# A re-planned instruction order, and softmax row sums accumulated in the PSUM score bank

### What is the reference?

```python
sim = jnp.einsum('bhnd,bhmd->bhnm', q, k) * DH ** (-0.5)
a = jax.nn.softmax(sim, axis=-1)
o = jnp.einsum('bhnm,bhmd->bhnd', a, v)
o = o.transpose(0, 2, 1, 3).reshape(xq.shape[0], xq.shape[1], MID)
return o @ wo + bo
```

### Which lines change?

`accum_out` of the exps no longer goes to an SBUF tile: the sum of each head is written to the first column of that head's scores in the same PSUM bank. The reciprocal reads the four sums from there, and it, no longer the exp, is the step that empties the bank. The tile `sums` is gone.

```diff
-        add(ACTE, f"exp{g}", 1.372, (DVE, f"max{g}"), empties=f"S{g}")
-        add(DVE, f"rcp{g}", 0.08, (ACTE, f"exp{g}"))
+        add(ACTE, f"exp{g}", 1.26, (DVE, f"max{g}"))
+        add(DVE, f"rcp{g}", 0.084, (ACTE, f"exp{g}"), empties=f"S{g}")
...
-                                                    bias=negmax[p][:, h:h + 1], accum_out=sums[p][:, h:h + 1])
+                                                    bias=negmax[p][:, h:h + 1], accum_out=bank(u, j * N, j * N + 1))
...
-                    unit = UNIT[b, s, f"S{g}"]
-                    by, count = EMPTY[unit]
-                    if fresh(dve, done[by], count):
-                        dve.wait_ge(done[by], count)
-                    hs = slice(T4 * g, T4 * g + T4)
-                    nc.vector.reciprocal(rinv[p][:, hs], sums[p][:, hs]).then_inc(done[DVE], 1)
+                    u = UNIT[b, s, f"S{g}"]
+                    count = DONE[ACTE, f"exp{g}", b, s]
+                    if fresh(dve, done[ACTE], count):
+                        dve.wait_ge(done[ACTE], count)
+                    row_sums = bank(u).rearrange("p (h m) -> p h m", h=T4)[:, :, 0]
+                    nc.vector.reciprocal(rinv[p][:, T4 * g:T4 * g + T4], row_sums).then_inc(done[DVE], 1)
```

The rest of the diff is the plan. The cost tables have new numbers; ranks and bank reserves are given per step and layer instead of per step and kind of layer; and a table `NUDGE` adds to the ranks of single samples and layers, anew for each 300 steps laid out. The start of a step is worked out with a wait per engine, a second wait, and a charge for both leaving and entering a layout of TensorE's array:

```diff
-def switch(old, new):
-    if old == new:
-        return 0.05 if old == "col64" else 0
-    return LEAVE_TILED.get(old, 0) or ENTER_TILED.get(new, 0)
+def switch(old, new, key):
+    return 0.0 if old == new else LEAVE[old] + ENTER["turned" if is_transpose(key) else new]
...
-    rank = {key: way[key] - AGE * key[3] + FAVOUR.get(kind_of(key), 0) + TURN[key[3]] for key in cost}
+    stable = {key: way[key] - AGE * key[3] + FAVOUR.get(kind_of(key)[:2], {}).get(key[2], 0) + TURN[key[3]] for key in cost}
...
+        if len(end) % STRETCH == 0:
+            nudges = NUDGE.get(len(end) // STRETCH, {})
+            rank = {key: stable[key] + nudges.get(key[2:], (0, 0, 0))[CLASS[key[0]]] for key in cost}
...
+            able += switch(array, tiling[key], key)
+            if t > able and sum(waits[f] > covered[e, f] for f in waits) > 1:
+                t += SECOND_WAIT
+        elif e == ACTE and table_for[key] not in (None, table):
+            able += TABLE_LOAD
+        start = max(able, t, arrival(key))
+        if port[key] and e == DVE and pool_from <= start - 0.06 < pool_to:
+            start = pool_to + PORT_SWITCH
```

More of the change, by code:

```diff
@@ L42 @@
 PE, DVE, ACTE, POOL = ENGINES = "TensorE", "VectorE", "ScalarE", "GpSimd"
[L45 to L48, removed]
+WAIT = {PE: 0.323, DVE: 0.128, ACTE: 0.142, POOL: 0.118}
+SECOND_WAIT = 0.062
+TABLE_LOAD = 1.283
 PORT_SWITCH = 0.04
-FIRST_STEP = 5.0
-WINDOW, PHASE, IDLE_BELOW, BUSY_FROM, HALVED = 3.413, 1.0, 0.4, 0.8, 1.95
-ENTER_TILED = {"row32": 0.094, "row64": 0.094, "col32": 0.12, "col64": 0.1}
@@ L55 @@
[L55 to L63, removed]
-FAVOUR = {
[L67 to L82, removed]
@@ L85 @@
-KEEP = {
[L86 to L92, removed]
+WINDOW, PHASE, IDLE_BELOW, BUSY_FROM, HALVED = 3.413, 0.9, 0.4, 0.8, 1.95
@@ new lines @@
+ENTER = {"col64": 0.131, "col32": 0.137, "row64": 0.179, "row32": 0.179, "whole": 0.166, "turned": 0.12}
+LEAVE = {"whole": 0.03, "row32": 0.0, "col32": 0.0, "col64": 0.02, "row64": 0.02}
+AGE = 15.469017005200767
+TURN = [28.7217284682698, 5.9762387720388, -10.422915494800689, 8.94691073027411, -13.742448683909416, 15.877555248778378, -16.921420282417127, 18.356938666793617, 9.057799006613848, 4.079985256926373, -34.61133505363347, -5.670754923178546, -30.265147387513807, 26.300050628045817, -0.677934196589011, 32.346829976080876]
@@ new lines @@
+KEEP = {
+    (PE, "D"): {8: 2}, (PE, "FOLD"): {10: 1, 4: 1}, (PE, "G"): {9: 4}, (PE, "K"): {0: 1, 1: 1, 6: 2, 7: 1},
+    (PE, "KV"): {3: 2, 4: 2}, (PE, "MODA"): {0: 1}, (PE, "MODB"): {0: 2}, (PE, "MX"): {10: 4, 4: 2, 9: 1},
+    (PE, "O"): {0: 1, 1: 1, 6: 2, 7: 1}, (PE, "PJ"): {1: 1, 10: 3, 3: 2, 7: 1, 9: 2},
+    (PE, "PT"): {0: 1, 10: 2, 4: 2, 6: 1, 7: 3, 9: 3}, (PE, "Q"): {0: 1, 3: 2, 4: 4, 6: 1, 7: 3}, (PE, "RS"): {9: 3},
+    (PE, "S"): {0: 1, 10: 2, 3: 2, 4: 3, 6: 2, 7: 1, 9: 3}, (PE, "T"): {1: 1, 10: 3, 4: 3, 5: 1, 6: 1, 7: 1, 9: 2},
+    (PE, "U0"): {2: 3, 8: 2}, (PE, "U1"): {11: 2, 8: 1}, (PE, "V"): {0: 2, 1: 3, 7: 2, 9: 2}}
@@ L95 @@
+DISLIKE = {"whole": 0.0, "row32": 0.0, "row64": 0.0, "col32": 0.0, "col64": 0.0}
+STRETCH = 300
+CLASS = {PE: 0, DVE: 1, POOL: 1, ACTE: 2}
+NUDGE = {
[121 rows of a table added]
 GROUP = {"Q0": 0, "K0": 1, "Q1": 2, "K1": 3}
@@ L108, in steps_of @@
     if (b, s) == (0, 0):
-        for part, products, sums in (("MODA", 0.45, 1.3), ("MODB", 4.4, 3.6)):
+        for part, products, sums in (("MODA", 0.45, 1.384), ("MODB", 4.5, 4.4)):
             add(PE, part, products, fills=(part,))
@@ L112, in steps_of @@
     before = [(DVE, "sum", b - 1, s)] if b else [(DVE, "sum", LAST, s - STREAMS)] if s >= STREAMS else []
-    add(DVE, "stats", 0.2 if b else 0.4, *before)
-    add(DVE, "aggr", 0.275 if b else 0.4, (DVE, "stats"))
-    add(POOL, "power", 0.52 if b else 0.61, (DVE, "aggr"))
+    add(DVE, "stats", 0.202 if b else 0.4, *before)
+    add(DVE, "aggr", 0.279 if b else 0.4, (DVE, "stats"))
+    add(POOL, "power", 0.51 if b else 0.66, (DVE, "aggr"))
     if b == 0:
-        add(POOL, "xb", 0.41, (DVE, "stats"))
+        add(POOL, "xb", 0.418, (DVE, "stats"))
     elif b == L3_CROSS:
-        add(POOL, "gb", 0.41, (DVE, "sum", L3_SELF - 1, s), (DVE, "G", L3_SELF, 0))
-        add(POOL, "xb", 0.41, (POOL, "gb"), *before)
+        add(POOL, "gb", 0.424, (DVE, "sum", L3_SELF - 1, s), (DVE, "G", L3_SELF, 0))
+        add(POOL, "xb", 0.418, (POOL, "gb"), *before)
     elif OUT_ROW[b] is not None:
-        add(POOL, "xb", 0.41, *before)
+        add(POOL, "xb", 0.418, *before)
     add(DVE, "norm", 0.255 if b else 0.47, (POOL, "power"))
     add(PE, "T", 0.109, (DVE, "norm"), fills=("T",))
-    add(DVE, "T", 0.32, (PE, "T"), (DVE, "MODA" if b < 2 else "MODB", 0, 0), empties="T")
+    add(DVE, "T", 0.298, (PE, "T"), (DVE, "MODA" if b < 2 else "MODB", 0, 0), empties="T")
     total = (POOL, "xb") if OUT_ROW[b] is not None else (DVE, "norm")
@@ L136, in steps_of @@
             if k == "rope":
-                add(DVE, n, 1.262, (PE, n), *([(POOL, "xb")] if (b, n) == (0, "K1") else []), empties=n)
-                add(POOL, "R" + n, 1.236, (DVE, n))
+                add(DVE, n, 1.25, (PE, n), *([(POOL, "xb")] if (b, n) == (0, "K1") else []), empties=n)
+                add(POOL, "R" + n, 1.231, (DVE, n))
             else:
-                add(DVE, n, 0.6, (PE, n), empties=n)
+                add(DVE, n, 0.59, (PE, n), empties=n)
         for i in range(2):
             add(PE, f"V{i}", 0.861, source, (DVE, "T"), fills=(f"V{i}",))
-            add(ACTE, f"V{i}", 0.48, (PE, f"V{i}"), empties=f"V{i}")
+            add(ACTE, f"V{i}", 0.488, (PE, f"V{i}"), empties=f"V{i}")
         if k == "rope":
-            add(PE, "S0", 1.9, *[(POOL, "R" + n) for n in ("Q0", "K0", "Q1", "K1")], fills=("S0", "S1", "S2", "S3"))
+            add(PE, "S0", 1.817, *[(POOL, "R" + n) for n in ("Q0", "K0", "Q1", "K1")], fills=("S0", "S1", "S2", "S3"))
         for i in range(2 if k == "flat" else 0):
-            add(PE, f"S{2 * i}", 0.98, (DVE, f"Q{i}"), (DVE, f"K{i}"), fills=(f"S{2 * i}", f"S{2 * i + 1}"))
+            add(PE, f"S{2 * i}", 0.893, (DVE, f"Q{i}"), (DVE, f"K{i}"), fills=(f"S{2 * i}", f"S{2 * i + 1}"))
     elif k == "small":
@@ L152, in steps_of @@
             add(DVE, "squares", 0.21, (DVE, "HC"))
[L153 to L156, removed]
+            add(PE, "VAR", 0.13, (DVE, "squares"), fills=("VAR",))
+            add(DVE, "VAR", 0.082, (PE, "VAR"), empties="VAR")
+            add(POOL, "inverse", 2.87, (DVE, "VAR"))
+            add(DVE, "factors", 0.13, (POOL, "inverse"))
             add(PE, "RS", 0.223, (DVE, "factors"), fills=("RS",))
-            add(DVE, "heads", 1.15, (PE, "RS"), empties="RS")
-            add(DVE, "keys", 0.6, (DVE, "heads"))
+            add(DVE, "heads", 0.86, (PE, "RS"), empties="RS")
+            add(DVE, "keys", 0.586, (DVE, "heads"))
             if s == 0:
-                add(PE, "G", 0.65, fills=("G",))
+                add(PE, "G", 0.748, fills=("G",))
                 add(DVE, "G", 0.46, (PE, "G"), empties="G")
@@ L168, in steps_of @@
                 if s == 0:
-                    add(PE, "FOLD", 0.9, fills=("FOLD",))
-                    add(DVE, "FOLD", 0.7, (PE, "FOLD"), empties="FOLD")
+                    add(PE, "FOLD", 0.77, fills=("FOLD",))
+                    add(DVE, "FOLD", 0.6, (PE, "FOLD"), empties="FOLD")
                 source = (DVE, "FOLD", b, 0)
             add(PE, "KV", 0.446, (DVE, "T"), source, fills=("KV",))
-            add(DVE, "K", 0.6, (PE, "KV"))
+            add(DVE, "K", 0.66, (PE, "KV"))
             add(PE, "Q", 0.223, (DVE, "T"), fills=("Q",))
-            add(ACTE, "Q", 0.25, (PE, "Q"), empties="Q")
+            add(ACTE, "Q", 0.259, (PE, "Q"), empties="Q")
             ready = [(DVE, "K"), (ACTE, "Q")]
```

(151 more changed lines are left out.)

67 lines of the change are left out of this document (60 added, 7 removed), and 121 rows, old and new, of the table NUDGE.

### What did one profiled run look like?

How to read it: one execution, slowest core, us unless ns; L and a number is a source line. 1 busy time by engine, 2 the same in 40 slices (tenths; PEclk the granted TensorE clock), 3 DMA queues, 4 the chain that set the end, 5 groups by cost and what they waited for, 6 DMA issues and landing times.

```text
span 1463.5 us, 40756 instructions
## 1 busy us (share of the span) xinstructions
PE 1392.6 (95%) x15146; PEld 1162.2 (79%) x15146; DVE 1317.9 (90%) x3619; ACT 1136.5 (78%) x4910; POOL 867.6 (59%) x985
## 2 busy tenths in 40 slices
PE   6999899999999999999999999999999999999987
PEld 6888688887878788778887887788877888888855
DVE  7988989989999998898899999999999898899797
ACT  2667879767787888797788858658789888879685
POOL 5655744646676674663556577776675453556463
PEclk9999999999999999999999999999999999999989
DMA  9300000000000000000000000000000000000000
GB/s 292 131 2 2 2 2 7 2 13 8 13 7 4 9 2 2 1 8 2 7 7 8 18 9 8 12 4 9 2 2 2 2 2 7 12 2 7 13 7 6
DMA packets 17558, 23.83 MB, mean 16 GB/s; under 512 B 4672, under 2 KB 13904, under 8 KB 17360
## 3 DMA queue, kind: packets, MB, share of 16 engines
q1 hardware_dynamic: 15664, 17.49, 4.0%
q10 hardware_dynamic: 1696, 3.72, 0.7%
HBM read 20.13 MB, written 1.07 MB: 14 GB/s over the span
## 4 chain that ended last, share of the span: by engine, by line
PE 60%; DVE 24%; ACT 10%; POOL 3%; issue 1%; ACTq 0%; DMA 0%; SPq 0%; DVEq 0%
PE ps L801 11%; PE ps L925 10%; ACT E L1015 7%; DVE negmax L1322 6%; PE ps L952 6%; PE ps L817 5%; PE ps L966 5%; PE ps L827 5%; PE ps L888 4%; PE ps L902 3%; DVE E L1487 3%; PE ps L977 3%; PE ps L939 2%; POOL E L1163 2%; PE ps L915 2%; DVE E L1390 2%
## 5 line engine op out<-in xcount | busy, mean ns | idle before, releaser
L1015 ACT ACTIVATE E<-ps,negmax 128x128 f32<-128x128 f32 x2048 | 730.4, 430 | 55.4 <-DVE negmax L1322 51.2
L1163 POOL TENSOR_TENSOR E<-E,rinv 128x512 f32<-128x512 f32 x456 | 482.4, 1067 | 259.1 <-DVE rinv L1331 257.4
L1015 ACT ACTIVATION_READ_ACCUMULATOR E<-ps,negmax 128x1 f32 x2048 | 541.9, 270 | 0.0
L1322 DVE TENSOR_REDUCE negmax<-ps 128x4 f32<-128x512 f32 x512 | 331.4, 681 | 26.7 <-PE ps L888 12.7
L925 PE MATMUL ps<-consts,E 128*128 128x128 f32 x2048 | 294.7, 279 | 17.4 <-POOL E L1163 7.0
L925 PEld LDWEIGHTS ps<-consts,E 128*128 128x128 f32 x2048 | 231.0, 143 | 87.7 <-POOL E L1163 36.6
L1053 ACT ACTIVATE E<-ps 128x512 f32<-128x512 f32 x243 | 149.5, 633 | 105.0 <-PE ps L925 104.3
L1487 DVE COPY E<-ps 128x512 f32<-128x512 f32 x269 | 180.6, 682 | 10.7 <-PE ps L925 9.1
L1156 POOL TENSOR_TENSOR E<-E,prod 128x512 f32<-128x512 f32 x117 | 148.6, 1277 | 49.5 <-DVE prod L1393 36.3
L1102 POOL TENSOR_TENSOR rstd<-ve,consts 128x1 f32<-128x1 f32 (+1 forms) x192 | 110.2, 576 | 110.5 <-DVE ve L1275 103.2
L952 PE MATMUL ps<-E,VV 128*64 128x128 f32 x2048 | 132.2, 277 | 2.7 <-ACT E L1015 1.4
(11 more groups left out here) (154 smaller groups left out, 2745.4 us busy)
## 6 DMA issues: line engine op xcount, KB each, us to landing
VV<-all_gates SPq DMA_DIRECT2D x16, 192.0 KB, 3.0
w_f<-res_f SPq DMA_DIRECT2D x6, 256.0 KB, 10.5
w_cq<-res_cq SPq DMA_DIRECT2D x2, 512.0 KB, 9.8
w_co<-res_co SPq DMA_DIRECT2D x2, 512.0 KB, 12.9
w_f<-res_f SPq DMA_DIRECT2D x2, 512.0 KB, 8.4
out_x<-X SPq DMA_DIRECT2D x16, 64.0 KB, 1.5
E<-in_x SPq DMA_DIRECT2D x15, 64.0 KB, 1.8
w_ck<-res_ck SPq DMA_DIRECT2D x2, 384.0 KB, 11.1
```

Of the source, the lines that this page charges most:

```text
L1015: last = nc.scalar.activation(E[p][:, h, :], bank(u, j * N, (j + 1) * N), ACT.Exp, bias=negmax[p][:, h:h + 1], accum_out=sums[p][:, h:h + 1])
L1163: tt(e, e, rinv[p][:, T4 * g:T4 * g + T4].unsqueeze(2).broadcast_to([N, T4, N]), ALU.mult).then_inc(done[POOL], 1)
L1322: nc.vector.tensor_reduce(negmax[p][:, T4 * g:T4 * g + T4], bank(u).rearrange("p (h m) -> p h m", h=T4), AX, ALU.max, negate=True).then_in ...
```

### How fast was the old version?

| what | before |
|---|---|
| median of 3 runs | 1463.74 us |
| span of the profiled execution | 1463.5 us |
| profiled: TensorE busy | 1392.6 us (95%) |
| profiled: VectorE busy | 1317.9 us (90%) |
| profiled: ScalarE busy | 1136.5 us (78%) |
| profiled: GpSimd busy | 867.6 us (59%) |
| TensorE busy from 50 to 1400 us | 1304.9 of 1350 us |
| chain that ended last | TensorE 60%, VectorE 24%, ScalarE 10%, GpSimd 3%, issue 1% |
| reciprocals (line 1331) | 512, mean 170 ns |
| mean granted TensorE clock | 0.992 |

### What did the forecast say?

The prediction took TensorE to set the end, busy for 1392.6 of 1463.5 us. From 1464 us it took 37 for the new order and added 2 for the later release: 1429 us, 1388 to 1464 in 8 of 10 cases.

### Faster or slower?

New time over old: 0.9872, so faster.

The kernel takes 1445.07 us after the change (median of 4 runs, 1444.93 to 1445.36) against 1463.76 us before in the same runs: a ratio of 0.9872 with a 95% interval of 0.9858 to 0.9886, 18.7 us less. The forecast was 1429 us.

What follows compares the result with a forecast made beforehand.

Steps and rivals of the forecast that it cites:

- 37 us won by the new order: TensorE's instruction order: the new order wins back a quarter of some 150 us within reach, about 37 us.
- 2 us lost to the later release of the score bank: Score banks come free after the reciprocal, not the exps: an added VectorE turn, 512 times, mostly hidden, charged 2 us.
- nothing for the row sums' new place: ScalarE's exps with sums, 0.35 us a head: no row showed a row sum written to PSUM, so nothing was counted.
- The 150 us: TensorE: some 108 us of restarts and layout changes in four matmul groups, plus about 45 us idle, within an order's reach.
- The way to the slower side: Score banks wait for busy VectorE, 0.3 us each, a third reaching TensorE: costs 51 us, 1478 us; slower by over 0.2%: 0.14.

### Why the prediction missed its reasons and held its direction

The prediction was 1429 us, in a range of 1388 to 1464 us, from three terms: 37 us won by the new order, 2 us lost to the later release of the score bank, and nothing for the row sums' new place. The kernel took 1445.07 us, 18.7 us less than before. Direction and range held, but by luck: taken alone, the order that was to win 37 us lost 14, and the row sums counted at nothing made up for it.

**The main cause.** The gain is made by the two parts together. The row sums, written to PSUM instead of SBUF, shorten an exp with its sum from 0.344 to 0.301 us from start to start, and with it ScalarE's busy time by 53 us; and the new order is one that needs them this short. With the sums alone put back into SBUF, and order and waits as in the change, the kernel took 1478.9 us: 34 us more than the change, and slower than before. In the order of before, the faster sums alone (written and not read) took it from 1463.3 to 1456.0 us. From there the new order, also with sums written and not read, comes to 1442.2 us, and the later release with the read of the sums adds 2.9 us, which is within the intervals: 7.3 + 13.9 - 2.9 = 18.3 us, the measured gain but for 0.4 us.

**The row sums were counted at nothing: the first step that failed.** No row of the kernel before had a row sum written to PSUM, and the prediction put the unknown at zero. But the diff held a sign: the plan's cost of the four exps of a bank falls there from 1.372 to 1.26 us, which for 512 banks is 57 us of ScalarE, near the 53 us measured. And the profile said what that could be worth: exps held 7.4% of the chain that ended last, 108 us, and 0.112 of 1.372 us off each four is 8% of it, an estimate of some 9 us in the order of before. The faster sums measured 7.3 us in that order and 35.2 us in the new one (1477.32 to 1442.16 us, the bank released by the exp in both).

**The order was to win back a quarter of 150 us: the second step that failed, in sign.** The 150 us were an estimate: 108 us that four groups of TensorE's matmuls took above the pace of unbroken chains, and some 45 us in which TensorE stood idle. That an order can reach a quarter of them was an assumption without a row. The new order alone, with row sums in SBUF and the bank released by the exp, took 1477.3 us, 14 us more than before. With fast sums it is worth 13.9 us. So the term should have read 14 us, and only together with the sums. In the four groups 15 us of the 108 us came back in the change, but only 8 us in the new order alone, where TensorE was busy for as long as before (1394.6 against 1392.6 us) and idle for 10 us longer (80.9 against 70.9).

**Why slower exps hurt this order so much.** Engines run fixed queues that meet at semaphores. On average ScalarE has room (busy for 76% of the span after the change, 77% with the slow sums), but the new order packs its exps more closely: 42% of them stand in unbroken runs of 16 or more in ScalarE's queue, 32% in the order of before. It also puts the reciprocals closer behind them: with the slow sums VectorE, at its reciprocals, waited for exps for 47.1 us in the new order and for 7.4 us in the order of before. With the sums back in SBUF, ScalarE's share of the chain that ended last went from 8% to 34%, and pieces of up to 32 exps in a row, 11.2 us long, appeared in it. In the other direction there is little to gain: with no row sums at all a head takes 0.25 us, ScalarE is busy for 112 us less, and the kernel takes 1441.8 us, 3 us below the change. TensorE and VectorE have 65% and 26% of the chain there, ScalarE 2%.

**The later release was charged 2 us: the size was right, for the new order only.** There it measured 1.6 us with sums in SBUF, and 2.9 us together with the read of sums in PSUM, both within the intervals. The way to the slower side that the prediction named, banks that wait for a busy VectorE, is real: with the sums in PSUM, read and released by the reciprocal, in the order of before (29 of 512 reciprocals moved ahead, so that the queues can't block each other), the kernel took 1571.0 us, 115 us more than with the sums unread and the bank released by the exp, and TensorE waited for reciprocals for 97 us instead of 2. The new order can afford the release because its reciprocals stand closer behind the exps: with sums that nobody reads they start 0.48 us after a bank's last exp and sum on average, in the order of before 0.94 us.

**What stays open.** The new order was run with slow sums, but no order with the same effort behind it was laid out for slow sums. So it isn't shown that sums in SBUF can't reach 1445 us; shown is that these two orders don't. Nor is it shown which of the new tables (waits, layout charges, ranks for each stretch) made the order better with fast sums; none was taken out by itself. And no run separates, in the 115 us, the later release from the read of the sums and the 29 moved reciprocals; the 97 us of waits for reciprocals speak for the release.

### What carries over to other kernels?

Where a plan fixes the queues, a change to one instruction's cost and the plan are one change: price a part by running it with the other part held, and expect the two to be worth more, or less, together than their sum. An engine that is busy for three quarters of the span can still be on the path; look at its share of the chain, and at the longest runs of one kind of work in it, before a term for it is set to zero, and at the costs that the plan itself has for it. When a buffer is to be released by a later step, see first where that step stands in its queue: the same release, with the read of the sums, cost 3 us in one order and 115 us in another.

### What did the hardware show that was not expected?

Only the place of the 128x1 row sum changed, not that of the 128x128 result, and yet an exp with its sum went from 0.344 to 0.301 us from start to start, in either order. In both kernels the read of the sum starts 0.25 us after the exp; the next exp starts 0.10 us after that with the sum in SBUF, and 0.05 us after it with the sum in PSUM. Leaving the sum out gives 0.25 us a head, so a sum costs some 0.09 us in SBUF and 0.05 us in PSUM. VectorE's reciprocal of four sums that lie 128 columns apart in PSUM took 174 ns, against 170 ns from SBUF before and 172 ns from SBUF in the new order: reading them there costs next to nothing.
